# Six recurrent layers on one core: plain fp32 products in layer 1 as well, paired loads, gating ahead of sums

**Trace summary.** The page is one execution under the profiler, slowest core; times in us unless marked ns, Lnnn a source line. Parts: engine busy times, 40 slices in busy tenths (PEclk is TensorE's granted clock), DMA queues, the critical chain, the costliest instruction groups (busy, mean ns, idle before and its releaser), DMA issues.

```text
span 62.9 us, 1040 instructions
## 1 busy us (share of the span) xinstructions
PE 55.6 (88%) x385; PEld 49.3 (78%) x385; DVE 41.9 (67%) x67; ACT 35.4 (56%) x60; POOL 35.6 (57%) x35
## 2 busy tenths in 40 slices
PE   0998999999899769799999999999999999998700
PEld 0695888699697658699899989998999899987400
DVE  0446994696989999955586557755685558657820
ACT  2506999337719509849744575747644675414530
POOL 4075387788820620499786987759986558710000
PEclk9999999999999999999999999999999999999997
DMA  0969997377575000000000000000000000022564
GB/s 0 111 193 287 352 416 262 71 210 146 161 192 179 16 0 0 0 0 0 0 0 0 0 0 10 0 5 5 0 0 0 0 0 0 0 79 88 174 205 130
DMA packets 6197, 5.18 MB, mean 82 GB/s; under 512 B 2107, under 2 KB 5947, under 8 KB 6192
## 3 DMA queue, kind: packets, MB, share of 16 engines
q1 hardware_dynamic: 4224, 3.68, 19.7%
q0 software_dynamic: 1184, 1.43, 7.5%
q10 hardware_dynamic: 784, 0.01, 0.7%
HBM read 8.92 MB, written 1.05 MB: 158 GB/s over the span
## 4 chain that ended last, share of the span: by engine, by line
PE 62%; DVE 18%; DMA 7%; issue 4%; ACT 3%; SPq 1%; DVEq 0%
PE prod L401 23%; PE turned L418 19%; PE prod L410 11%; PE prod L374 10%; DMA w<-hh_dram 7%; DVE pre L322 7%; DVE gp L317 6%; DVE wr L300 3%; DVE sl L305 2%; ACT sh L265 1%; ACT s L266 1%; DVE pre L364 1%; DVE gp L360 1%; SPq L169 1%; ACT s L280 1%
## 5 line engine op out<-in xcount | busy, mean ns | idle before, releaser
L230 POOL TENSOR_TENSOR sl<-s,sh 128x512 fp32r<-128x512 f32 x16 | 21.0, 1312 | 12.9 <-ACT s L266 12.9
L322 DVE TENSOR_TENSOR pre<-turned,s 128x512 f32<-128x512 f32 x23 | 15.9, 690 | 12.0 <-PE turned L418 12.0
L401 PE MATMUL prod<-wr,sh 128*128 128x256 f32 x160 | 22.9, 285 | 0.7 <-DVE wr L300 0.5
L265 ACT ACTIVATE sh<-pre 128x512 fp32r<-128x512 f32 x20 | 12.6, 631 | 17.3 <-DVE pre L322 17.2
L401 PEld LDWEIGHTS prod<-wr,sh 128*128 128x128 f32 x160 | 20.5, 190 | 1.1 <-DVE wr L300 0.7
L418 PE MATMUL turned<-ident,gp 128*128 128x128 f32 x96 | 15.7, 284 | 1.2 <-DVE gp L317 0.9
L317 DVE TENSOR_TENSOR gp<-prod,gate 128x512 f32<-128x512 f32 x23 | 15.5, 681 | 1.4 <-DMA gate<-gates_dram,half_of 1.4
L266 ACT ACTIVATE s<-pre 128x512 f32<-128x512 f32 x23 | 14.2, 616 | 3.7 <-DVE pre L322 3.7
L410 PE MATMUL prod<-wr,sl 128*128 128x256 f32 x80 | 14.4, 300 | 0.3 <-DVE sl L305 0.3
L418 PEld LDWEIGHTS turned<-ident,gp 128*128 128x128 f32 x96 | 10.3, 140 | 5.0 <-DVE gp L317 4.3
L410 PEld LDWEIGHTS prod<-wr,sl 128*128 128x128 f32 x80 | 10.8, 190 | 0.6 <-DVE sl L305 0.6
(11 more groups left out here) (24 smaller groups left out, 16.4 us busy)
## 6 DMA issues: line engine op xcount, KB each, us to landing
w<-hh_dram SPq DMA_DIRECT2D x6, 256.0 KB, 3.5
s<-state_t_dram SPq DMA_DIRECT2D x4, 256.0 KB, 4.8
out_t_dram<-s SPq DMA_DIRECT2D x3, 256.0 KB, 2.9
out_t_dram<-s SPq DMA_DIRECT2D x2, 128.0 KB, 2.0
gate<-gates_dram,row_of POOLq DMA_INDIRECT x6, 3.9
gate<-gates_dram,half_of POOLq DMA_INDIRECT x4, 5.3
last_row<-gates_dram ACTq DMA_DIRECT2D x1, 6.0 KB, 2.1
tok<-token_dram SPq DMA_DIRECT2D x1, 4.0 KB, 1.6
```

Source lines behind the costliest of these rows:

```text
L230: nc.gpsimd.tensor_tensor(sl[:, q], s[:, q], sh[:, q].bitcast(f32), ALU.subtract).then_inc(sl_pool[q], 1)
L265: nc.scalar.activation(sh[:, q], pre[:, q], ACT.Tanh).then_inc(sh_ready[q], 1)
L322: nc.vector.tensor_tensor(pre[:, q], turned[q][:, :, :], s[:, q], ALU.add).then_inc(pre_ready[q], 1)
L401: nc.tensor.matmul(banks[t][:, t, :], sh[:, q, c, t * P:(t + 1) * P], wr[:, l, c, half], start=half == 0 and c == 0 and t == tiles[0], sto ...
```

**Starting point.**

| | before |
|---|---|
| time, median of 3 runs | 65.48 us (65.44 to 66.23) |
| profiled execution, its own time | 65.02 us |
| its span | 62.9 us |
| PE busy | 55.6 us (88%) |
| PEld busy | 49.3 us (78%) |
| DVE busy | 41.9 us (67%) |
| ACT busy | 35.4 us (56%) |
| POOL busy | 35.6 us (57%) |
| granted TensorE clock, mean | 0.994 |

**Task.**

```python
# r_state (1024, 256) f32, r_token (1024,) int32
# ih (6, 4000, 256) f32, hh (6, 256, 256) f32
for i in range(6):
    gate = ih[i][token]
    state = tanh(state + (state @ hh[i]) * gate)
```

**Modification.** Weights 0 are loaded from ScalarE's queue, the other loads wait so that two are under way at a time; the gathers' bounds are put into registers once, ahead; layer 1 uses plain products, the split starts with layer 2, and all low parts are GpSimd's; the steps run in natural order, each turn behind the whole product of the next step, and VectorE gates a step before it sums the one before.

```diff
@@ -43,16 +43,12 @@
 ACT_FILLS = [(1, 2, 1), (3, 2, 2), (1, 3, 1), (1, 4, 2), (3, 4, 2), (1, 6, 2), (3, 6, 2), (1, 0, 2), (3, 0, 2)]
-WEIGHTS_AFTER = {2: 2, 3: 4, 4: 6, 5: 7}
-DVE_LOW_STATE = [0, 1, 2, 3]
-POOL_LOW_STATE = [4, 5, 6, 8, 7] + list(range(9, LAST_LAYER))
-DVE_LOW_WEIGHTS = [1, 2]
-POOL_LOW_WEIGHTS = {5: 3, 9: 4, 13: 5}
+FIRST_SPLIT = 2 * QUARTERS
+LOW_STATE = list(range(FIRST_SPLIT - QUARTERS, LAST_LAYER))
+LOW_WEIGHTS_BEHIND = {5: 3, 9: 4, 13: 5}
 ROUND_BEHIND = {0: 2, 4: 3, 8: 4, 12: 5}
@@ -173,13 +167,19 @@
                 sp.dma_start(tok[:, :], token).then_inc(tok_in, 16)
                 load_state(0)
-                load_weights(0)
+                sp.wait_ge(state_in[0], 16)
                 load_state(1)
+                sp.wait_ge(w_in[0], 16)
                 load_state(2)
+                sp.wait_ge(state_in[1], 16)
                 load_state(3)
+                sp.wait_ge(state_in[2], 16)
                 load_weights(1)
-                for l, t in WEIGHTS_AFTER.items():
-                    sp.wait_ge(gate_in[t], 16)
+                sp.wait_ge(state_in[3], 16)
+                load_weights(2)
+                for l in range(3, LAYERS):
+                    sp.wait_ge(w_in[l - 2], 16)
                     load_weights(l)
                 for q in range(QUARTERS - 1):
@@ -196,6 +196,9 @@
             @block.gpsimd
             def _(pool):
+                last_fetched = nc.gpsimd.to_reg(VOCAB - 2)
+                last_half_fetched = nc.gpsimd.to_reg(2 * (VOCAB - 2))
                 nc.gpsimd.memset(ident[:, :], 0.0).then_inc(ident_zero, 1)
                 pool.wait_ge(ident_zero, 1)
                 nc.gpsimd.affine_select(out=ident[:, :], in_=ident[:, :], compare_op=ALU.not_equal, fill=1.0,
@@ -212,7 +215,7 @@
                     nc.gpsimd.indirect_dma_start(
                         gate[:, t, SECOND_HALF], None, half_table,
                         bass.IndirectOffsetOnAxis(half_of[:, t:t + 1].bitcast(u32), 0),
-                        element_offset=HALF, bounds_check=2 * (VOCAB - 2), oob_is_err=False,
+                        element_offset=HALF, bounds_check=last_half_fetched, oob_is_err=False,
                     ).then_inc(gate_in[t], 16)
                 def gather(t):
@@ -221,17 +224,17 @@
                     nc.gpsimd.indirect_dma_start(
                         gate[:, t], None, table,
                         bass.IndirectOffsetOnAxis(row_of[:, t:t + 1].bitcast(u32), 0),
-                        bounds_check=VOCAB - 2, oob_is_err=False,
+                        bounds_check=last_fetched, oob_is_err=False,
                     ).then_inc(gate_in[t], 16)
                 def low_state(n):
                     q = n % QUARTERS
                     pool.wait_ge(s_ready[q], done(n))
-                    nc.gpsimd.tensor_tensor(sl[:, q], s[:, q], sh[:, q].bitcast(f32), ALU.subtract).then_inc(sl_pool[q], 1)
+                    nc.gpsimd.tensor_tensor(sl[:, q], s[:, q], sh[:, q].bitcast(f32), ALU.subtract).then_inc(sl_ready[q], 1)
                 def low_weights(l):
-                    pool.wait_ge(wh_ready, l)
-                    nc.gpsimd.tensor_tensor(wr[:, l, :, 1], w[:, l], wr[:, l, :, 0].bitcast(f32), ALU.subtract).then_inc(wl_pool, 1)
+                    pool.wait_ge(wh_ready, l - 1)
+                    nc.gpsimd.tensor_tensor(wr[:, l, :, 1], w[:, l], wr[:, l, :, 0].bitcast(f32), ALU.subtract).then_inc(wl_ready, 1)
                 pool.wait_ge(halves_ready, 1)
                 for t in PLAIN_TILES:
@@ -241,14 +244,16 @@
                     gather(t)
                 for t in PLAIN_TILES:
                     gather_second_half(t)
-                for n in POOL_LOW_STATE:
+                low_weights(2)
+                for n in LOW_STATE:
                     low_state(n)
-                    if n in POOL_LOW_WEIGHTS:
-                        low_weights(POOL_LOW_WEIGHTS[n])
+                    if n in LOW_WEIGHTS_BEHIND:
+                        low_weights(LOW_WEIGHTS_BEHIND[n])
             @block.scalar
             def _(act):
                 act.dma_start(last_row[:, :, :], last_row_v).then_inc(row_in, 16)
+                act.dma_start(w[:, 0], w_v[0]).then_inc(w_in[0], 16)
                 def fill(i, t, count):
                     act.wait_ge(spread_ready, i + 1)
@@ -261,14 +266,13 @@
                 def tanh(n):
                     q = n % QUARTERS
                     act.wait_ge(pre_ready[q], done(n))
-                    if n < LAST_LAYER:
+                    if FIRST_SPLIT - QUARTERS <= n < LAST_LAYER:
                         nc.scalar.activation(sh[:, q], pre[:, q], ACT.Tanh).then_inc(sh_ready[q], 1)
                     nc.scalar.activation(s[:, q], pre[:, q], ACT.Tanh).then_inc(s_ready[q], 1)
                 for i, t, count in ACT_FILLS:
                     fill(i, t, count)
-                round_weights(1)
-                for n in [0, 1, 2, 4, 3, 5, 6, 8, 7] + list(range(9, STEPS - 1)):
+                for n in range(STEPS - 1):
                     tanh(n)
                     if n in ROUND_BEHIND:
                         round_weights(ROUND_BEHIND[n])
@@ -295,15 +299,6 @@
                     dve.wait_ge(spread_ready, i + 1)
                     nc.vector.tensor_copy(filled(i, t, count), filling(i, count)).then_inc(filled_dve, 1)
-                def low_weights(l):
-                    dve.wait_ge(wh_ready, l)
-                    nc.vector.tensor_tensor(wr[:, l, :, 1], w[:, l], wr[:, l, :, 0].bitcast(f32), ALU.subtract).then_inc(wl_dve, 1)
-                def low_state(n):
-                    q = n % QUARTERS
-                    dve.wait_ge(s_ready[q], done(n))
-                    nc.vector.tensor_tensor(sl[:, q], s[:, q], sh[:, q].bitcast(f32), ALU.subtract).then_inc(sl_dve[q], 1)
                 def gates_of(n, first, count):
                     l, q = divmod(n, QUARTERS)
                     return gate[:, q * TPQ + first:q * TPQ + first + count, l * HIDDEN:(l + 1) * HIDDEN]
@@ -321,36 +316,26 @@
                     dve.wait_ge(turn_ready[q], done(n))
                     nc.vector.tensor_tensor(pre[:, q], turned[q][:, :, :], s[:, q], ALU.add).then_inc(pre_ready[q], 1)
-                for i, t, count in DVE_FILLS:
+                for i, t, count in DVE_FILLS[:5]:
                     fill(i, t, count)
                 gating(0)
-                low_weights(1)
+                for i, t, count in DVE_FILLS[5:]:
+                    fill(i, t, count)
+                gating(1)
                 sum_up(0)
-                gating(1)
-                low_state(0)
+                gating(2)
                 sum_up(1)
-                gating(2)
+                sum_up(2)
+                gating(3)
                 gating(4)
-                low_state(1)
-                sum_up(2)
+                sum_up(3)
+                gating(5)
                 sum_up(4)
-                gating(3)
-                gating(5)
-                low_state(2)
-                low_weights(2)
-                sum_up(3)
                 gating(6)
                 sum_up(5)
-                low_state(3)
-                sum_up(6)
-                gating(8)
-                sum_up(8)
-                gating(7)
-                sum_up(7)
-                gating(9)
-                for n in range(10, STEPS - 1):
+                for n in range(7, STEPS - 1):
+                    gating(n)
                     sum_up(n - 1)
-                    gating(n)
                 q, n = LAST_QUARTER, STEPS - 1
                 dve.wait_ge(prod_ready[q], LAYERS)
@@ -368,33 +353,22 @@
                 def plain(n):
                     l, q = divmod(n, QUARTERS)
                     pe.wait_ge(w_in[l], 16)
-                    pe.wait_ge(state_in[q], 16)
+                    if l == 0:
+                        pe.wait_ge(state_in[q], 16)
+                    else:
+                        pe.wait_ge(s_ready[q], l)
                     for t in range(TPQ):
                         for c in range(KC):
                             last = nc.tensor.matmul(prod[q][:, t, :], s[:, q, c, t * P:(t + 1) * P], w[:, l, c, :],
                                                     start=c == 0, stop=c == KC - 1)
                     last.then_inc(prod_ready[q], 1)
-                def wait_low_weights(l):
-                    if l in DVE_LOW_WEIGHTS:
-                        pe.wait_ge(wl_dve, l)
-                    else:
-                        pe.wait_ge(wl_pool, l - len(DVE_LOW_WEIGHTS))
-                def wait_low_state(n):
-                    q = n % QUARTERS
-                    if n in DVE_LOW_STATE:
-                        pe.wait_ge(sl_dve[q], done(n))
-                    else:
-                        pe.wait_ge(sl_pool[q], done(n) - 1)
                 def high(n, tiles, banks):
                     l, q = divmod(n, QUARTERS)
-                    wait_low_weights(l)
-                    pe.wait_ge(sh_ready[q], l)
+                    pe.wait_ge(wl_ready, l - 1)
```

(31 more changed lines are left out.)

**Forecast.** TensorE was taken as the bound, busy 55.6 of 62.9 us. Step 10 would start 2.7 us sooner, less 0.5 us for slow first products and 0.5 us for waits: net gain 1.7 us, 63.8 us, range 62.8 to 65.2.

**Effect.** Run time went down by 6.2%.

| | before | after |
|---|---|---|
| time, median of 10 runs | 65.81 us (65.44 to 66.25) | 62.29 us (61.37 to 64.78) |
| ratio | | 0.9383 (0.9326 to 0.9441) |
| profiled execution, its own time and span | 65.02 us, 62.9 us | 61.43 us, 59.5 us |
| PE, PEld busy | 55.6 us, 49.3 us | 52.4 us, 48.9 us |
| DVE, ACT, POOL busy | 41.9, 35.4, 35.6 us | 37.2, 32.8, 36.2 us |

The ratio leaves out disturbed runs of the kernel after, at 62.5 us and above, with a mean granted clock down to 0.973, which the medians of ten include (these alone give 5.3%). Beside the kernel before on another chip the same kernel took 62.03 us against 65.12 us, ratio 0.9554 (0.9483 to 0.9625), so the gain is 4.5 to 6.2%.

What follows compares the result with a forecast made beforehand.

Steps and rivals of the forecast that it cites:

- The failing step: From step 9 on: TensorE runs without a gap, one rounded product and one turn in 2.03 us.
- the stretch from product 10 on and the tail: TensorE's work from step 10 to the end: the change leaves it nearly as it is.
- the part up to product 10: Start to step 10, 29.81 us before: 2.7 us sooner, less 0.5 and 0.5 us given back, net 1.7 us.
- the forecast's terms: Up to step 10: first plain product at 5.8 us, then 8 plain products, 2 rounded and 9 turns in 21.3 us.
- another 1.0 put aside for slow first products and waits: Before step 10: 0.5 us for the first three plain products, 6.19 us not 5.2, and 0.5 us for waits.
- The four swapped products: Four rounded products become plain, 2.22 against 2.03 us with turn: costs TensorE about 0.8 us, spares waits for low parts.
- a pair behind a pair would miss its product: Early loads, two at a time: a pair after a pair may just miss its product; shares 0.5 us of waits.
- the sum of step 0: On VectorE, now behind the gating of tiles 2 and 3, whose gathers take 3.9 us; shares 0.5 us of waits.
- The 2.9 us that the forecast took for a lone load: Early loads: a lone 256 KB load takes about 2.9 us; on the slow side, chained loads take 4.5 us each.
- the first gating would come sooner: First gating, which waited 1.39 us for its gather until 11.50 us: sooner, as fewer loads compete; no size given.

**Why the prediction was wrong.**

- **What failed.** It forecast 63.8 us (62.8 to 65.2), a gain of 1.7 us, and the kernel took 62.29 us, faster by 6.2%. The direction was right and the mechanism behind most of the gain was missed. The failing step was to take 2.03 us, the distance between two rounded products with a turn, for the time that TensorE needs, because PE showed no gap, and to conclude that the stretch from product 10 on and the tail would stay nearly as they were. That VectorE now gates a step before it sums the one before was part of the change, and got no term at all. Two errors had opposite signs: the part up to product 10 was forecast 0.5 us too good, while 2.2 us behind it were missed, so the time came out nearer than the reasoning.
- **The main cause.** It is the order of VectorE's queue. In the kernel before, VectorE summed step n-1 before it gated step n. The sum waited for the turn of n-1, and the turn of n for the gating: turn 0.66, sum 0.61 and gating 0.68 with the hand-overs made a ring, a chain of waits from one turn to the next, of 2.04 us per step, while TensorE's own work took 1.88. With the gating ahead the ring is open, and product 10 to product 22 takes 22.78 us instead of 24.46, the tail 8.09 instead of 8.63. With the two lines of VectorE swapped back in the new kernel the step was 2.04 us again and the time 64.97 us, 0.4% below the kernel before. With them swapped in the old kernel alone, the step was 1.91 us and the time 63.71 us against 65.26 us; that swap alone brings 1.6 of the 3.4 us of span.
- **Why the place of the turn alone would not do.** Moved behind the whole product, the turn gives the gating room, but the ring turn, sum, gating stays closed, as the run with the lines swapped back shows. With the gating ahead and the turn between the parts the step is 1.92 us. There the turn starts 0.07 us behind the end of the gating, with its weights loaded 0.01 us ahead instead of 0.10. The 0.04 us per step are shown; that this second ring makes them is read from those starts and was not tried by itself.
- **Queue order and modelled ends.** In the Trainium skill, "TensorE: Matmul & The Clock Gate", section "Architectural detail", VectorE is a strict FIFO, while TensorE can pull a weight load ahead of matmuls under way. This case's traces agree: with the two lines swapped back in the new kernel a product was done at 36.85 us, and VectorE, idle until 37.49, gated it only at 38.10, behind the sum; and the turn's weights went 0.10 us ahead once nothing held them. The Trainium skill, "Perfetto Trace Analysis", section "Tensor Engine Instruction", says that the end of a TensorE instruction is estimated. Here PE was 100% busy from 30 to 54 us in both kernels, at 2.04 and at 1.88 us per step, while the weight loads were busy for 22.12 us of these 24 before and for 24.00 after.
- **The head.** Product 10 was forecast 1.7 us sooner, at 28.1 us, and came 1.18 us sooner, at 28.63 (at 29.19 in an execution of the same kernel on a second chip, so the gain of the head is 0.6 to 1.2 us). By the forecast's terms the first turn would start at 11.0 us, with another 1.0 put aside for slow first products and waits; it started at 13.12. From there to product 10 its terms give 16.1 us, and it took 15.5. The four swapped products were put 0.19 us dearer each; without the ring in the comparison it is 0.29 us (2.17 against 1.88), 1.2 us for four. In return the waits of 0.30, 0.33, 0.51 and 0.43 us that the kernel before had between 16 and 27 us, for gating and for low parts made by VectorE, are gone; in exchange all low parts are GpSimd's, and just behind its start product 10 waits 0.27 us for one, which is counted in the next stretch. Together, first turn to product 10 went from 17.56 to 15.51 us, but the first turn came 0.87 us later.
- **The loads.** The forecast feared that a pair behind a pair would miss its product, and put 0.5 us of waits on it and the sum of step 0. State 1 did land late, at 9.46 us, and TensorE waited 1.94 us for it. The 2.9 us that the forecast took for a lone load is a row of stores; the loads of the states took 3.5 to 5.8 us in the new kernel. That the first gating would come sooner with fewer loads beside its gather held: 10.72 us instead of 11.50, and 11.17 with all loads at once again. But with all loads at once the kernel took 62.22 us beside 62.03, and its span was 59.4 us beside 59.5: the first product of layer 1 needs the tanh of step 0, whose sum stands behind two gatings and two fills on VectorE, and starts at 15.5 to 15.9 us either way (with all loads at once TensorE waited 0.63 us for that tanh).
- **The bounds.** A gather behind a gather that waits for nothing shows 0.30 us of issue in both kernels and takes 0.95 to 1.00 us after, 0.95 to 1.19 before. The last one ends at 17.7 us before and 18.3 us after. So no gain of the registers shows on the path. They were not tried alone.
- **How much the rest is worth.** The new kernel without its gating ahead gains 0.4% (0.9957). So plain products in layer 1, loads, bounds, natural order and the moved turn are together worth 0.3 us by themselves, and about 1.8 us of span on top of the swap in the old kernel (61.3 to 59.5 us). The parts do not add up: with the ring closed, the moved turn lengthens the tail to 9.19 us, from 8.63 in the kernel before. How the head's gain divides between the plain products and the new order was not measured.

**What to carry to other kernels.**

An engine that looks busy all through a steady stretch may still be paced by a ring through another one. Add the chain that leads from an operation back to itself one step later, through every queue it passes, and compare it with the distance of two starts; if they are equal, the ring sets the pace, and here reordering the other engine's queue opened it. Small repeated waits of the weight loads (here 0.16 us in each step) are where this ring showed.

**What the runs showed beyond that.**

Product 8 started at 24.83 us in one execution of the new kernel and at 25.42 us in another on a second chip, where TensorE had waited 1.05 us for the load of the table's last row; from there to product 22 both took 26.58 us. On that second chip the kernel with the turn between the parts, which is the same up to product 8, reached it at 24.48 us. The head can so differ by 0.9 us from one execution to the next, which is most of the 1.18 us that it gained here, while the steady stretch repeats to 0.01 us.

Moving all low parts to GpSimd takes them off VectorE, but GpSimd's queue has its own order: the low weights of layer 3 stand there between two low states, and the low part of product 10 waits 0.27 us for them in both executions of the new kernel. Whether moving them further back would bring this time was not tried.
